# One-hot matrices of a graph network: VectorE input moved to PSUM in one layer, work moved to ScalarE in the other

### What is the reference?

```python
h = jnp.maximum(_layernorm(x), 0.0)
agg = jax.ops.segment_sum(h[src], dst, num_segments=6250)
x = x + jax.nn.relu(((1.0 + eps[0]) * h + agg) @ W1 + b1) @ W2 + b2
h = jnp.maximum(_layernorm(x), 0.0)
hx = jnp.einsum('ni,rio->rno', h, weight)                 # 8 relations
agg = jax.ops.segment_sum(hx[edge_type, src], dst, num_segments=6250)
x = x + agg * 0.5 ** 0.5 + h_bias + (h @ loop_weight) * 0.5 ** 0.5
```

### Which lines change?

Layer one's column numbers are copied once into a free part of a PSUM bank, and the VectorE comparison reads them there. Layer two's one-hots are made by ScalarE: eight squares of (edge's number minus column number), one for each tile, then one ReLU of 1 minus the square over the whole group. They have semaphores of their own. The offsets of one kind are computed three at a time instead of two.

```diff
+        steps_p = bank[7][:, 4 * GB:4 * GB + W]
...
+            def typed_one_hots(g):
+
+                seq = NR + g - HG1
+                if seq - 2 >= NR:
+                    act.wait_ge(s_bin, first_bin[g - 1])
+                else:
+                    act.wait_ge(s_group, seq - 1)
+                for k in range(KT):
+                    last = nc.scalar.activation(onehot[:, seq % 2, k], iota_p[:], ACT.Square,
+                                                bias=typed[:, g, k:k + 1], scale=-1.0)
+                last.then_inc(s_apart, 1)
+                act.wait_ge(s_apart, g - HG1 + 1)
+                nc.scalar.activation(onehot[:, seq % 2], onehot[:, seq % 2], ACT.Relu, bias=one1[:], scale=-1.0
+                                     ).then_inc(s_typehot, 1)
...
+                    if q == 2 and r == PRE + NR - 1:
+                        act.wait_ge(s_typeC, 4)
+                        typed_one_hots(HG1)
...
+                    if q == 0 and HG1 + r + 1 < NG:
+                        typed_one_hots(HG1 + r + 1)
...
-                    for i in range(2 * s - 28, min(2 * s - 26, NSUP1)):
+                    for i in range(3 * s - 42, min(3 * s - 39, NSUP1)):
...
+            dve.wait_ge(s_listT, 12)
+            nc.vector.tensor_copy(steps_p, iota_p[:, 0:W]).then_inc(s_steps, 1)
+            dve.wait_ge(s_steps, 1)
...
                 nc.vector.tensor_tensor(
-                    onehot[:, g % 2, :, 0:W], iota_p[:, 0:W].unsqueeze(1).broadcast_to([P, KT, W]),
+                    onehot[:, g % 2, :, 0:W], steps_p.unsqueeze(1).broadcast_to([P, KT, W]),
                     local[:, g].unsqueeze(2).broadcast_to([P, KT, W]), ALU.is_equal).then_inc(s_onehot, 1)
-
-            def typed_one_hots(g):
-                seq = NR + g - HG1
-                if seq - 2 >= NR:
-                    dve.wait_ge(s_bin, first_bin[g - 1])
-                else:
-                    dve.wait_ge(s_group, seq - 1)
-                nc.vector.tensor_tensor(
-                    onehot[:, seq % 2], iota_p[:].unsqueeze(1).broadcast_to([P, KT, P]),
-                    typed[:, g].unsqueeze(2).broadcast_to([P, KT, P]), ALU.is_equal).then_inc(s_onehot, 1)
...
-                    pe.wait_ge(s_onehot, seq + 1)
+                    pe.wait_ge(s_typehot, g - HG1 + 1)
```

More of the change, by code:

```diff
@@ L484, in gnn_program @@
         COUNT1, DENSED1 = (2, 3, 6, 7), 5
+        steps_p = bank[7][:, 4 * GB:4 * GB + W]
+        assert 4 * GB + W <= 512
         s_pad = sem("s_pad")
@@ L563, in gnn_program @@
         s_iotas = sem("s_iotas")
+        s_steps = sem("s_steps")
+        s_apart = sem("s_apart")
+        s_typehot = sem("s_typehot")
         s_key1 = sem("s_key1")
@@ L1453, in _ @@
                         group_one_hots(g + 1)
-                    if q == 2 and g + 1 == NR:
-                        typed_one_hots(HG1)
                     if q == 3 and was is not None:
@@ L1515, in _ @@
                             join_edge(finals[r], first_bin[min(g, NG)])
-                        if g + 1 < NG:
-                            typed_one_hots(g + 1)
                     for i in range(supers_by(s - 1), supers_by(s)):
```

### Where does the old version spend its time?

How to read it: one execution, slowest core, us unless ns; L and a number is a source line. 1 busy time by engine, 2 the same in 40 slices (tenths; PEclk the granted TensorE clock), 3 DMA queues, 4 the chain that set the end, 5 groups by cost and what they waited for, 6 DMA issues and landing times.

```text
span 2950.9 us, 49491 instructions
## 1 busy us (share of the span) xinstructions
PE 2445.6 (83%) x16874; PEld 2221.3 (75%) x16874; DVE 1490.6 (51%) x3457; ACT 812.9 (28%) x1701; POOL 2189.1 (74%) x2184
## 2 busy tenths in 40 slices
PE   2779899999999977889999997767667878778888
PEld 1568899999998975768888886666666767667777
DVE  7866666665677545554444443222222244444443
ACT  6776655555444222122211100000000000000101
POOL 4577777777777767777777777777777777777774
PEclk8799999999999988999999998888888889998999
DMA  8343444444444436333333333333333433333432
GB/s 247 102 115 112 113 121 124 124 124 120 130 124 125 119 119 209 99 97 104 104 104 102 103 108 107 112 109 110 109 107 111 115 107 111 111 109 113 114 114 77
DMA packets 163598, 345.70 MB, mean 117 GB/s; under 512 B 40011, under 2 KB 93193, under 8 KB 163346
## 3 DMA queue, kind: packets, MB, share of 16 engines
q0 software_dynamic: 104064, 284.04, 34.2%
q1 hardware_dynamic: 58604, 56.08, 6.0%
q10 hardware_dynamic: 678, 2.40, 0.3%
HBM read 315.09 MB, written 27.27 MB: 116 GB/s over the span
## 4 chain that ended last, share of the span: by engine, by line
POOL 34%; PE 13%; issue 11%; DVE 3%; DMA 2%; DVEq 1%; ACT 0%; POOLq 0%; ACTq 0%
POOL rows L779 34%; PE psum L1783 5%; PE psum L1822 5%; PE psum L1695 2%; DMA rows<-h_rows,src_idx 2%; DVE big L1482 1%; PE psum L1658 1%; DVEq L1473 1%; PE psum L1811 1%; DVE big L1308 1%; PE psum L1741 0%; DVE onehot L1358 0%; PE psum L1734 0%; DVE w L1502 0%; DMA rest_rows<-x 0%
## 5 line engine op out<-in xcount | busy, mean ns | idle before, releaser
L779 POOL DMA_INDIRECT rows<-h_rows,src_idx x2166 | 2157.5, 996 | 700.1 <-issue 651.2
L1783 PE MATMUL psum<-onehot,rows 128*128 128x128 f32 x5548 | 857.4, 308 | 340.6 <-DMA rows<-h_rows,src_idx 304.4
L1783 PEld LDWEIGHTS psum<-onehot,rows 128*128 128x128 f32 x5548 | 794.9, 219 | 399.5 <-DMA rows<-h_rows,src_idx 339.9
L1482 DVE TENSOR_TENSOR big<-big,psum 128x256 f32 x792 | 333.0, 420 | 679.8 <-PE psum L1783 558.9
L1714 PE MATMUL psum<-onehot,rows 128*128 128x80 f32 x3116 | 457.4, 272 | 32.5 <-DMA rows<-h_rows,src_idx 32.3
L1714 PEld LDWEIGHTS psum<-onehot,rows 128*128 128x128 f32 x3116 | 436.3, 198 | 55.0 <-DMA rows<-h_rows,src_idx 40.1
L1680 PE MATMUL psum<-big 128*128 128x128 f32 x2744 | 416.1, 280 | 9.3 <-DVE big L1291 9.3
L1680 PEld LDWEIGHTS psum<-big 128*128 128x128 f32 x2744 | 397.6, 195 | 24.0 <-DVE big L1291 8.9
L1822 PE MATMUL psum<-store,big 128*128 128x256 f32 x1568 | 346.4, 379 | 0.0
L1822 PEld LDWEIGHTS psum<-store,big 128*128 128x128 f32 x1568 | 297.9, 190 | 40.5
L1665 PE MATMUL psum<-e_keys,e_node 128*128 128x490 f16 x784 | 279.1, 389 | 52.7 <-DVE e_keys L1266 36.4
(11 more groups left out here) (172 smaller groups left out, 1551.2 us busy)
## 6 DMA issues: line engine op xcount, KB each, us to landing
rows<-h_rows,src_idx POOLq DMA_INDIRECT x2166
h_rows<-h SPq DMA_DIRECT2D x49, 128.0 KB
rest_rows<-x SPq DMA_DIRECT2D x49, 128.0 KB
w<-rest_rows SPq DMA_DIRECT2D x49, 128.0 KB
rows<-in_x_dram SPq DMA_DIRECT2D x12, 512.0 KB, 9.1
h_rows<-big SPq DMA_DIRECT2D x12, 512.0 KB, 5.3
x_in<-in_x_dram SPq DMA_DIRECT2D x48, 128.0 KB
out_dram<-w SPq DMA_DIRECT2D x48, 128.0 KB
```

Source lines behind the costliest of these rows:

```text
L779: pool.indirect_dma_start(out=rows[:, b, k], out_offset=None, in_=table, in_offset=bass.IndirectOffsetOnAxis(ap=of[:, k:k + 1], axis=0),). ...
L1482: nc.vector.tensor_tensor(cols, cols, bank[bin_bank[n]][:, 0:C * P].rearrange("p (r w) -> p r w", r=C * R), ALU.add).then_inc(s_binned, 1)
L1783: mm = nc.tensor.matmul(bank[bin_bank[n]][:, c * P:(c + 1) * P], rows[:, b, k, c * P:(c + 1) * P], onehot[:, seq % 2, k], start=first_one, ...
```

### How fast was the old version?

| | |
|---|---|
| median of three runs | 2957.11 us |
| the profiled execution, its time and its span | 2952.73 us, 2950.9 us |
| busy: TensorE, VectorE, ScalarE, GpSimd | 2445.6, 1490.6, 812.9, 2189.1 us |
| the gathers (line 779) | 2166 times, 996 ns each on average |
| idle time of GpSimd before gathers | 700.1 us, of it 651.2 us with nothing to wait for (issue), 27.3 us for products of layer one |
| one-hots of layer one (line 1348) | 98 times, 818 ns each |
| one-hots of layer two (line 1358) | 174 times, 1219 ns each |
| chain that ended last | GpSimd 34%, TensorE 13%, issue 11%, VectorE 3% |

### Did it help?

Run time went down by 2.5%.

The changed kernel takes 2884.48 us, median of four runs (2883.35 to 2884.63), against 2955.52 us for the kernel before (four runs, 2953.43 to 2959.79). The medians are 71.0 us or 2.4% apart; the ratio on record, against the first three runs of the kernel before (median 2957.11 us), is 0.9754, 95% interval 0.9741 to 0.9766. The two profiled executions have spans of 2950.9 and 2882.8 us, 68.1 us apart.

A forecast was written before the change was run, and what follows sets the result against it. The prediction took GpSimd's stream of gathers as the bound. Its terms, 6 + 17 + 30 + 1 - 2 = 52 us, gave some 2905 us, and 2903 with a little more from the gathers; 8 times in 10 between 2878 and 2928.

The forecast's parts named there:

- A gather is held until VectorE lets go: Layer two: a gather begun 0.26 us into a one-hot took 1.77 us instead of 0.95, waiting for VectorE.
- The price of 0.34 us for each late one-hot: Layer two after 1860 us: 101 one-hots alone hold gathers, each adding 0.34 us of excess.
- Which share reaches the end: All stretches: only part of the gathers' saving shortens the kernel: 6 us in layer one, 17 of 24, 30 of 34.
- counting stretch: Layer two before 1860 us: 70 one-hots cost gathers 24 us; 17 credited, as TensorE alternates with the gathers.
- stretch after it: Layer two after 1860 us: 30 of 34 us credited, the chain being pure gathers, later shared with final products.
- layer one, up to layer two's first gathers: Layer one: its one-hots hold gathers for 15 us in all; 6 us credited because TensorE is busy 97%.
- last rounds: End of the kernel: a 1.22 us one-hot leaves VectorE's chain of additions, gaining 1 us more.
- ScalarE's price: ScalarE's squares and ReLU, some 3.7 us per 10 us round, bind only where TensorE catches up: 2 us subtracted.
- The strongest way to a slower kernel, ScalarE late in each round: One-hots 0.6 us late in 174 rounds would cost 104 us against 54 gained, near 3007 us; chance of slower 0.04.

The follow-up runs named there:

- this part run alone: The kernel before with only layer one's column numbers copied to PSUM and read there, layer two untouched: 2941.52 us against 2952.6, ratio 0.9963.

### Why was the prediction right, and which terms were too small?

**The main cause.** The kernel runs at the pace of GpSimd's 2166 gathers, and VectorE's one-hot instruction, with both inputs in SBUF, held each gather that began during it (later than its first 0.03 us) until it ended. The change removed that: gathers cost 83.2 us less and the profiled span is 68.1 us shorter. The proof is a pair of kernels that differ in one operand. With the last 108 one-hots made by VectorE from column numbers in SBUF the kernel took 2916.24 us, with the same instructions reading them from PSUM 2886.42 us, and the gathers cost 38.4 us less in the second. The kernel with these one-hots on ScalarE took 2884.48 us, in a series where the kernel before took 2955.52 and not 2952.6; so what helps there is that this VectorE instruction no longer reads both inputs from SBUF, not that VectorE works less.

The Trainium skill (SBUF — State Buffer, section "Who interferes with whom") says that a VectorE instruction with two SBUF inputs contends with a GpSimd instruction that reads SBUF, and that one with at most one such input, outside the two-port modes, does not. The traces agree with both: mean excess 0.464 us for gathers begun in an SBUF one-hot, none (-0.002 us) in a PSUM one. The same section infers that such a two-input instruction does not hold descriptor generation up; these gathers, which take an index list from SBUF, were held, and the measurement decides. Whether it is their reading of that list that waits was not tested.

**"A gather is held until VectorE lets go": right.** This was read from one gather of 1.77 us. Over the whole trace of the kernel before 137 gathers began within layer-two one-hots, with a mean excess of 0.488 us, while 176 that began within the additions from PSUM had none (-0.001 us). What the forecast lacked is that a gather which begins in the first 0.03 us of a one-hot is not held; there the one-hot waits instead.

**The price of 0.34 us for each late one-hot: right, a little low.** It was worked out against 0.95 us for a gather; a free one is 0.947 us, which is 2.5 us over 818 gathers. With 108 one-hots put back in SBUF the gathers cost 38.4 us more, 0.356 us each.

**Which share reaches the end: the step that was mis-sized.** The forecast was 2903 us, a gain of 52 to 54 on the 2957.11 us then known; the kernel gained 71.0 us by its medians and 68.1 by the profiled spans. The terms of the sum came to 52 us against 68.1: 4.9 us too little for layer one, 3.5 for the counting stretch, 5.7 for the stretch after it, and 2 taken off for ScalarE. By the same gathers in both traces:

| term | forecast | measured |
|---|---|---|
| layer one, up to layer two's first gathers | 6 | 10.9 (11.1 with this part run alone) |
| counting stretch | 17 | 20.5 |
| stretch after it | 30 | 35.7 |
| last rounds | 1 | 1.0 |
| ScalarE's price | -2 | not separated; it is inside the rows above |

In layer one I had worked out 15 us of hold from the length of its one-hots and let only 6 of them through, because TensorE was busy 97% of a stretch of 200 us. Gathers there became 17.3 us cheaper, and GpSimd's waits for TensorE's products grew only from 27.3 to 34.9 us: some 10 us were left. High busy time of a second engine did not mean that it set the pace. Gathers fill three buffers ahead, and a good part of TensorE's remaining idle time was its own waiting for rows: 32.3 us before, 25.9 after.

After the counting stretch I held back 4 us for a chain shared with the final products. None of it was lost: TensorE's waits for rows in layer two fell from 304.4 to 278.6 us, so it still had room, and 36 us less on the gathers gave 35.7 us.

In the counting stretch I had put 24 us on the gathers and let 17 through; 28.3 us less on the gathers gave 20.5, nearly the same share. GpSimd's waits for layer two's products rose from 5.6 us to 14.4, as this view of the waits of the kernel after shows (engine and line, what it waited for, us, times, longest; the first POOL line is layer one's). VectorE's waits for ScalarE's clearing of the count table (the middle line) are new: the kernel before has none.

```profile
POOL rows L784 <- PE psum L1728: 34.9, 18, 11.7
...
DVE big L1336 <- ACT big L979: 17.7, 5, 6.1
...
POOL rows L784 <- PE psum L1797: 14.4, 17, 5.0
```

ScalarE has a part in that. The chain of waits of the kernel after (start, us, what) runs there through the new one-hots and the clearing of the count table that stands behind them in ScalarE's order, to the counts, the products and the gather:

```profile
1433.90 2.46 ACT onehot L935 x8
...
1436.38 1.15 ACT onehot L939
1437.52 0.84 ACT big L979
...
1438.79 4.32 ACT big L979 x3
...
1443.25 0.57 DVE big L1336
...
1443.96 1.83 PE psum L1672 x4
1445.80 0.85 PE psum L1797 x4
1446.65 1.31 PE psum L1672 x4
1447.96 0.87 PE psum L1797 x4
...
1449.08 0.94 POOL rows L784
```

That gather waited 5.00 us, the longest of these waits, so ScalarE's new work gave back some of the 8 us. How much of the 8 is ScalarE's and how much TensorE's, which is busy 90% of that stretch, no run here separated.

**The strongest way to a slower kernel, ScalarE late in each round, did not come about.** ScalarE needs 425.2/1392 = 0.31 us for each square and 1.15 us for the ReLU, 3.6 us in a round of about 10 us (forecast: 3.7). No wait of TensorE for ScalarE's one-hots shows among its waits; ScalarE itself waited 469.6 us for products before it could start them.

### What carries over to other kernels?

Where GpSimd issues the transfers that set the pace, look at the longest of its issue instructions, not at their mean, and see which VectorE instruction each of them began in; an instruction that holds them costs time on the engine that sets the pace, though its own engine has room (VectorE was busy 51% here). Before moving such work to another engine, try one operand in PSUM: here it removed the hold at the same instruction length (1216 against 1218 ns), and left ScalarE free. It was tried for layer one and for the last 108 groups alone; in the counting stretch the PSUM bank used for it holds the counts' products. And do not discount a gain on the engine that sets the pace by the busy share of its neighbour, but by that neighbour's own waits.

### What did the runs show of the hardware that was not expected?

Reading the column numbers from PSUM did not lengthen the VectorE comparison at all: 814 against 817 ns at 128x640, 1216 against 1218 ns at 128x1024.

A VectorE comparison with only one large input can hold gathers too: 57 gathers began within the f16 comparison with a scalar (128x1568, in SBUF) of the kernel before, with a mean excess of 0.187 us. It makes 8.5 us of what is left in the changed kernel's counting stretch, where gathers still carry 541.38 - 556 x 0.95 = 13 us. No run here changed those instructions.
